# A graph and expert-bank block in one kernel: another order of the last chunks, and later loads of block three's weights

## The chip, the cores and the metric

The kernel runs on 1 core of one Trainium2 chip. Times are device microseconds (us) of one execution; before and after are compared by the median of several runs. The profiled execution is a single one, and its span (first to last instruction) is a little shorter than its own time.

## The reference

`x` has 1250 rows of 512 (1280 rows, 10 tiles of 128, when padded). Four blocks each add to it, each on a layernorm of `x`:

```python
x = x + L0_gnn(layernorm(x), edges)        # two graph convolutions with a gate
x = x + L0_ffn(layernorm(x))               # shared MLP and two banks of 8 routed experts
x = x + L1_gnn(layernorm(x), edge_weight)  # softmax-weighted graph, "block three"
x = x + L1_ffn(layernorm(x))               # "mix": gelu(x @ tril(W1).T + b1) @ tril(W2).T + b2
```

Block three: `M = x @ Wm + bm`, two weighted sums of `M` over the edges (outgoing and incoming), both together times `W1` plus `b1`, a layernorm with gamma and beta, relu, times `W2` plus `b2`, relu, and zero for nodes without an outgoing weight. The mix multiplies only the lower triangles of its two 512 x 512 weights.

## The kernel before, in words

Every engine has its own program, and they meet only in semaphores; an engine's instructions run in the order written. The order of the last two blocks is written out by hand, in four functions: `last_tensor`, `last_scalar`, `last_vector` and `last_sync`. All matmuls here are fp32.

**Experts (from L1893).** For each of 34 slots of 128 routed rows, TensorE turns the gathered rows (`turn_x`, L1976), multiplies them up (`up`, L1987), turns the gelu's result (`turn_h`) and multiplies down. ScalarE copies the turned rows out of PSUM (`save_x`, L2250) and takes the gelu. Between these, TensorE multiplies one-hot matrices of the edges into the weighted adjacency `A` (`graph.multiply`, `graph.products`; helper line L316), which VectorE builds and adds. At the first tile of the first bank (L2036 to L2041) the order on TensorE is `turn_x(0)`, `up(0)`, `turn_x(1)`, one batch of edge products, `turn_h(0)`, `up(1)`; ScalarE's is save_x(0), save_x(1), gelu(0), save_h(0).

**Hand-over to block three (L1915 to L1969, L2107 to L2132).** When the last expert rows are stored, POOL's queue gathers them back by row index: `back_first` for the first bank (done long before), then `back` for the second, ten indirect DMAs into a ring of four (L1927), each with a semaphore of its own, `got[t]`. SP's queue, free after the last store, loads `wm`, `w1` (l1_w1), `w2` (l1_w2) and `rows3` (gamma, beta and two biases as rows), all counted on `w3_in` (L1963 to L1966), and then waits for `lead` before `last_sync` loads the mix weights. In a loop over the ten row tiles VectorE adds the gathered rows to `X` (L2193 for the first bank, L2225 for the second), takes the statistics and norms; TensorE turns strips of `A` (`strip`, L2081), adds bias products (L2109), turns the normed tile (L2088) and multiplies by `wm` (`first_product`, L2096) and `w1` (L2104); ScalarE copies strips into `AT` (L2302), makes row sums (L2307), roots (L2319) and copies. TensorE waits for `w3_in` in the round t = 1.

**Block three and mix by chunks (`NC` = 5 chunks of 256 rows).** TensorE makes h1 of chunk c (`outgoing`, `incoming`), and then for the chunk before it `turn_h1`, `turn_hn`, `dense2`, and for the one before that `turn_x`. VectorE's `norm` norms h1 in PSUM (statistics, ScalarE's square root `root_h`, scale, gamma, beta, relu), `add` adds dense2's result to `X`, and `norm_x` takes the statistics of the new `X`, waits for ScalarE's root (`root_x`) and norms it for the mix. The mix of a chunk is `mix_up` (ten matmuls of a triangle in four strips, alternating between two PSUM banks, so that strip s waits for the gelu of strip s - 2), ScalarE's `gelu` of four strips into one of two `H` buffers, and `mix_down` (eight matmuls into two banks). VectorE adds the bias row (`add_bias`) and the product (`mix_add`), and SP stores the chunk. A square root and a gelu need different tables on ScalarE, so each switch between them has a table load.

PSUM sets part of the order: `dense2` and `mix_down` of even chunks use banks 5 and 6, `mix_down` of odd chunks banks 3 and 4, in which h1 and hn of block three are turned.

Of the kernel before, what the change touches and what calls it, by code (L numbers as in the profile page):

```python
# [26 lines left out]
P = 128  # L27
# [7 lines left out]
NC = NP // CH  # L35
# [36 lines left out]
NROW = _at  # L72
# [35 lines left out]
def build(nc, a, out, routed, expert_out):  # L108
    with ExitStack() as top:
# [286 lines left out]
        with ExitStack() as g1:  # L396
# [42 lines left out]
            with ExitStack() as ctx:  # L439
                RING, ON_ACT = 3, 3  # L440
# [722 lines left out]
        with ExitStack() as g2:  # L1163
# [3 lines left out]
            BANK_B = 2, 0  # L1167
# [332 lines left out]
            with ExitStack() as ctx2:  # L1500
# [9 lines left out]
                class Bank:  # L1510
# [39 lines left out]
                got = sems(ctx2, *(f"got{t}" for t in range(NT)))  # L1550
                (got_first, a_whole, w3_in, bias_mm, lead, tail, sums, turned, saved, act_saved, inv_step, valid_done, diags,
                 rows_mm, rows_saved) = sems(
                    ctx2, "got_first", "a_whole", "block3_w_in", "bias_mm", "lead_step", "tail_step", "row_sums", "a_turned",
                    "at_saved", "at_saved_act", "inv_step", "valid_done", "diags", "inv_rows_mm", "inv_rows_saved")
# [134 lines left out]
                def last_tensor(pe):  # L1689
# [21 lines left out]
                    pe.wait_ge(masked, 2 * KD)  # L1711
                    mix_up(pe, 0)

                    pe.wait_ge(out_step, OUTS * (NC - 1))
                    mix_down(pe, 0)
                    turn_hn(pe, NC - 1)
                    turn_x(pe, NC - 2)
                    mix_up(pe, 1)

# [3 lines left out]

                    pe.wait_ge(hnT_saved, NC)
                    mix_down(pe, 1)
                    turn_x(pe, NC - 1)
                    mix_up(pe, 3)

                    pe.wait_ge(out_step, OUTS * NC)
                    mix_down(pe, 2)  # L1730
                    mix_up(pe, 4)
                    mix_down(pe, 3)
                    mix_down(pe, 4)

                def last_scalar(act):
                    def root_h(c):
                        act.wait_ge(stat3, LNS * c + 2 * TPC)
                        act.activation(sd3[:, :], mv3[:, :, 1], ACT.Sqrt, bias=eps[:, 0:1]).then_inc(root3, 1)
# [24 lines left out]
                    with act.Fori(1, NC - 1) as c:  # L1763
# [3 lines left out]
                        save_x(c - 1)  # L1767
                    gelu(0)
                    root_h(NC - 1)
                    root_x(NC - 2)  # L1770
                    save_hn(NC - 1)
                    save_x(NC - 2)
                    gelu(1)
                    gelu(2)
                    root_x(NC - 1)
                    save_x(NC - 1)
                    gelu(3)
                    gelu(4)

                def last_vector(dve):  # L1780
# [41 lines left out]
                    def add(c):  # L1822
# [14 lines left out]
                        assert ch.n == OUTS  # L1837
                    def norm_x(c):

# [7 lines left out]
                        for j in range(TPC):  # L1847
                            dve.bn_aggr(mv4[:, j, :], st4[:, j, :]).then_inc(aggr4, 1)
                        dve.wait_ge(root4, c + 1)
                        dve.reciprocal(rstd4[:, :], std4[:, :]).then_inc(rstd_done4, 1)  # L1850
# [19 lines left out]
                    def chunk(c, before, x_before):  # L1870
                        norm(before)
                        outgoing_part(c)
                        if x_before is not None:
                            norm_x(x_before)
                        sum_parts(c)
                        add(before)
                    chunk(1, 0, None)
                    with dve.Fori(2, NC) as c:
                        chunk(c, c - 1, c - 2)
                    norm(NC - 1)  # L1880
                    norm_x(NC - 2)
                    add_bias(0)
                    mix_add(0)
                    add(NC - 1)
                    norm_x(NC - 1)
                    for c in range(1, NC):
                        add_bias(c)
                        mix_add(c)

# [43 lines left out]
                def _(sp):  # L1933
# [26 lines left out]
                    for j in range(ST - 3, ST):  # L1960
                        store(second_bank, j)
                    sp.wait_ge(second_bank.up_mm, ST)
                    sp.dma_start(wm[:, :, :], a["wm"].rearrange("(k p) f -> p k f", p=P)).then_inc(w3_in, 16)  # L1963
                    sp.dma_start(w1[:, :, :], a["l1_w1"].rearrange("(k p) f -> p k f", p=P)).then_inc(w3_in, 16)
                    sp.dma_start(w2[:, :], a["l1_w2"]).then_inc(w3_in, 16)
                    sp.dma_start(rows3[:, :], a["bias_rows"].to_broadcast([P, NROW])).then_inc(w3_in, 16)  # L1966
                    sp.wait_ge(second_bank.y_out, 16 * ST)
# [4 lines left out]
                def _(pe):  # L1972
# [63 lines left out]
                    turn_x(first_bank, 0)  # L2036
                    up(first_bank, 0, e0)
                    turn_x(first_bank, 1)
                    graph.products(pe, b_bank[0] + 1, BANK_B[0] - 1, (b_bank[0] + 1) % 2)
                    turn_h(first_bank, 0)  # L2040
# [77 lines left out]
                    for t in range(NT + 2):  # L2118
# [3 lines left out]
                        if t == 1:  # L2122
                            pe.wait_ge(w3_in, 64)
                        if 0 <= t - 2:
# [13 lines left out]

                    pe.wait_ge(rows_saved, 3)
                    last_tensor(pe)  # L2140

                @block.vector
                def _(dve):
# [98 lines left out]
                    for t in range(NT):  # L2242
                        after(dve, rows_mm, t - 7)
                        dve.tensor_scalar(diag[:, t % 8, :], ident[:, :], inv[:, t:t + 1], None, ALU.mult).then_inc(diags, 1)
                    dve.wait_ge(rows_saved, 3)
                    last_vector(dve)

# [154 lines left out]
```

## Time and profile before

| | before |
|---|---|
| median of 3 runs | 792.24 us (790.42 to 793.28) |
| profiled execution, its time | 790.7 us |
| its span | 788.8 us |
| mean granted TensorE clock | 0.983 of full |
| TensorE busy (matmul) | 725.0 us, 92% |
| VectorE busy | 510.3 us, 65% |
| ScalarE busy | 233.6 us, 30% |
| DMA, mean over the span | 94 GB/s |

A line of the timeline has the start, the length (both us), the engine, the line of the kernel, the operation, out<-in, the shape and the count of instructions merged into it; in brackets stands the idle time of the engine before it and what ended that. Matmul ends are modelled. An fp32 matmul appears as two instructions. PEclk is TensorE's granted clock as a share of full speed.

### The profile page before, as it was taken

What the parts mean: (1) busy time and instruction counts of PE and PEld (TensorE: products, weight loads), DVE (VectorE), ACT (ScalarE), POOL (GpSimd) and SP (SyncE); (2) the same over time, 40 slices, a digit from 0 to 9 for tenths busy, and PEclk for the clock granted to TensorE, in tenths of its full rate; (3) what the DMA queues carried; (4) which work ended last, traced back from release to release, by engine and by line L of the source; (5) the groups of instructions that cost most, each with busy time, mean ns of one, the idle gap of its engine ahead of it and who ended that gap; (6) DMA issues with size and microseconds to landing.
All of it is one profiled execution on the core that took longest, in us unless ns stands there. A gap on an engine that the chain in (4) does not pass through costs nothing.

```text
span 788.8 us, 13108 instructions
## 1 busy us (share of the span) xinstructions
PE 725.0 (92%) x4069; PEld 528.6 (67%) x4070; DVE 510.3 (65%) x1220; ACT 233.6 (30%) x469; POOL 82.6 (10%) x103
## 2 busy tenths in 40 slices
PE   3989998899999999698899999999999899999698
PEld 2545555685867888455577777677776578877565
DVE  5678887858030846568667787487784666277543
ACT  4511112611313311430022223322325566111440
POOL 8000000000000000617201000130001211000000
PEclk9999999999999999799999999999999899999999
DMA  9920000000030000654547634462223413000002
GB/s 308 405 110 1 1 1 2 1 0 1 1 130 1 1 0 1 208 210 187 208 154 254 207 107 145 124 208 83 80 85 98 147 38 107 1 0 0 27 27 78
DMA packets 39965, 73.82 MB, mean 94 GB/s; under 512 B 3600, under 2 KB 13652, under 8 KB 39659
## 3 DMA queue, kind: packets, MB, share of 16 engines
q1 hardware_dynamic: 35010, 57.18, 21.3%
q0 software_dynamic: 4496, 15.49, 5.8%
q8 instruction: 30, 0.49, 0.3%
q10 hardware_dynamic: 408, 0.50, 0.2%
q14 instruction: 21, 0.16, 0.1%
HBM read 47.65 MB, written 25.51 MB: 93 GB/s over the span
## 4 chain that ended last, share of the span: by engine, by line
PE 36%; DVE 5%; ACT 3%; issue 3%; DMA 2%; DVEq 1%; ACTq 0%
PE PS L1991 7%; PE PS L316 7%; PE PS L2006 6%; PE PS L1676 2%; PE PS L1685 2%; PE PS L2096 2%; PE PS L1980 2%; PE PS L1659 1%; PE PS L2104 1%; PE PS L1637 1%; PE PS L1628 1%; DMA back<-expert_out,slot 1%; PE PS L1999 1%; DMA xg<-routed 1%; PE PS L2109 1%
## 5 line engine op out<-in xcount | busy, mean ns | idle before, releaser
L316 PEld LDWEIGHTS PS<-hot_key_a,hot_w_a 128*128 128x128 bf16 x972 | 72.7, 98 | 29.8 <-issue 20.8
L316 PE MATMUL PS<-hot_key_a,hot_w_a 128*128 128x160 bf16 x972 | 87.6, 233 | 4.9 <-DVE A L273 2.1
L203 DVE TENSOR_TENSOR hot_w_a<-hot_src_a,part 128x768 bf16<-128x768 bf16 x162 | 85.6, 553 | 8.1 <-DVE hot_key_a L196 5.7
L417 PE MATMUL PS<-XT,w_gate 128*128 128x256 f32 x320 | 86.3, 393 | 0.0
L435 PE MATMUL PS<-w_gnn,XT 128*128 128x512 f32 x160 | 78.3, 615 | 2.1 <-DMA w_gnn<-in_gnn_w 2.1
L1991 PE MATMUL PS<-W,xgT 128*128 x272 | 67.4, 392 | 2.0 <-ACT xgT L2253 2.0
L2006 PE MATMUL PS<-W,hT 128*128 x136 | 65.3, 602 | 0.1
L417 PEld LDWEIGHTS PS<-XT,w_gate 128*128 128x128 f32 x320 | 55.6, 193 | 5.6 <-issue 1.4
L316 PEld LDWEIGHTS PS<-hot_key_c,hot_src_c 128*128 128x128 bf16 x324 | 26.1, 99 | 46.1 <-issue 20.7
L1991 PEld LDWEIGHTS PS<-W,xgT 128*128 128x128 f32 x272 | 49.9, 193 | 8.3 <-issue 2.7
L316 PE MATMUL PS<-hot_key_c,hot_src_c 128*128 128x160 bf16 x324 | 41.1, 236 | 8.5 <-DVE hot_key_c L196 7.6
L196 DVE TENSOR_TENSOR hot_key_a<-iota,key 128x960 bf16<-128x960 bf16 x54 | 35.4, 656 | 18.1 <-PE PS L316 11.1
L435 PEld LDWEIGHTS PS<-w_gnn,XT 128*128 128x128 f32 x160 | 28.4, 195 | 24.6 <-issue 22.0
L273 DVE TENSOR_TENSOR C<-C,PS 128x160 f32 x108 | 34.3, 317 | 14.6 <-PE PS L316 12.1
L786 PE MATMUL PS<-Cr,HP0hi 128*128 128x512 f32 (+1 forms) x120 | 41.7, 364 | 2.0 <-DVE HP0lo L637 2.0
L2257 ACT ACTIVATE h<-h 128x256 f32<-128x256 f32 x34 | 14.2, 417 | 97.2 <-DVE h L2153 94.3
L424 ACT ACTIVATE G<-PS,bcol 128x256 f32<-128x256 f32 x40 | 18.9, 473 | 77.0 <-PE PS L417 77.0
L786 PE MATMUL PS<-Cr,HP0lo 128*128 128x512 f32 (+1 forms) x120 | 41.2, 360 | 0.0
L786 PE MATMUL PS<-Cr,HP1hi 128*128 128x512 f32 (+1 forms) x120 | 40.8, 356 | 0.0
L786 PE MATMUL PS<-Cr,HP1lo 128*128 128x512 f32 (+1 forms) x120 | 40.5, 353 | 0.0
L747 ACT ACTIVATE XT<-mix 128x512 f32<-128x512 f32 (+1 forms) x24 | 12.7, 555 | 84.4 <-DVE mix L672 44.3
L273 DVE TENSOR_TENSOR A<-A,PS 128x160 f32 x108 | 34.0, 315 | 5.6 <-PE PS L316 4.5
(284 smaller groups left out, 1267.0 us busy)
## 6 DMA issues: line engine op xcount, KB each, us to landing
routed<-zeros SPq DMA_DIRECT2D x2, 4352.0 KB, 26.5
xg<-routed SPq DMA_DIRECT2D x34, 256.0 KB, 2.8
expert_out<-yo SPq DMA_DIRECT2D x34, 256.0 KB, 2.1
W<-in_W_sp SPq DMA_DIRECT2D x16, 512.0 KB, 8.5
X<-in_x SPq DMA_DIRECT2D x8, 512.0 KB, 6.3
W<-in_W_fq POOLq DMA_DIRECT2D x8, 512.0 KB, 5.1
W<-in_W_fq SPq DMA_DIRECT2D x8, 512.0 KB, 4.5
w_gnn<-in_gnn_w SPq DMA_DIRECT2D x2, 1024.0 KB, 14.7
```

What stands on the lines that cost most here:

```text
L196: return dve.tensor_tensor(to.rearrange("p r (m t) -> p r m t", t=2), iota[:, 0:n].rearrange("p (m t) -> p m t", t=2).unsqueeze(1).to_broa ...
L203: return dve.tensor_tensor(to.rearrange("p r (m t) -> p r m t", t=2), hot.rearrange("p r (m t) -> p r m t", t=2), pairs(part[:, m, :, :, : ...
L273: dve.tensor_tensor(window, window, self.bank(i, p)[:, 0:KW].rearrange("p (b w) -> p b w", w=W), ALU.add).then_inc(self.added, 1)
L316: mm = pe.matmul(self.bank(i, p)[:, 0:KW], rows[:, r, :], self.hot_key[:, p, r, :], start=(j == 0 and (s == 0 or not self.weighted)), stop ...
L417: m = pe.matmul(PS[4 + g % 2][:, 0:CH], w_gate[l][:, k, g * P:(g + 1) * P], XT[:, k, ds(c * CH, CH)], start=(k == 0), stop=(k == KD - 1))
L424: act.activation(G[:, g, ds(c * CH, CH)], PS[4 + g % 2][:, 0:CH], ACT.Sigmoid, bias=bcol[:, col:col + 1]).then_inc(gated, 1)
L435: m = pe.matmul(PS[6 + j][:, :], XT[:, k, t * P:(t + 1) * P], w_gnn[l][:, k, :], start=(k == 0), stop=(k == KD - 1))
L786: m = pe.matmul(PS[f][:, 0:n], part_of[:, s, f * P:(f + 1) * P], Cr[:, s, at:at + n], start=(s == 0 and i == 0), stop=(s == NT - 1 and i = ...
L1676: m = pe.matmul(PS[s % 2][:, 0:CH], wt[0][:, k, s * P:(s + 1) * P], XT[:, k, ds(c * CH, CH)], start=(k == 0), stop=(k == s))
L1685: m = pe.matmul(down_bank(c, j)[:, k * P:D], H[:, c % 2, k, j * P:(j + 1) * P], wt[1][:, k, k * P:D], start=(k == 0), stop=(k == KD - 1), ...
L1991: m = pe.matmul(PS[0][:, 0:FF], xgT[:, i, :], W1[k.b][:, ds(e * (KD * FF) + i * FF, FF)], start=(i == 0), stop=(i == KD - 1))
L2006: m = pe.matmul(PS[2][:, :], hT[:, f, :], W_down[k.b][:, ds(e * (2 * D) + f * D, D)], start=(f == 0), stop=(f == 1))
```

## The change

It has four edits.

1. In the last stretch the orders of TensorE, ScalarE and VectorE are written anew: on TensorE `mix_up(1)` follows `mix_up(0)`, and the later steps are placed differently; on ScalarE `gelu(1)` comes ahead of the roots of the last h1 chunk and the fourth x chunk, and `gelu(3)` ahead of `save_x` of the last chunk; on VectorE bias adds and `mix_add` calls are interleaved differently.
2. `norm_x` is cut into `stats_x` (statistics) and `norm_x` (root, reciprocal, norm). In the loop both stand together as before; at the end `stats_x(NC - 2)` and two bias adds come ahead of `norm(NC - 1)`.
3. SP waits for `got[0]` before it loads `wm` and `w1`, and for `got[RING]` (gather 4) before `w2` and `rows3`. The last two are counted on a semaphore of their own, `rows3_in`, for which TensorE and VectorE wait ahead of `last_tensor` and `last_vector`.
4. At the first expert tile the edge products come ahead of `turn_x(first_bank, 1)`.

```diff
--- before.py
+++ after.py
@@ -1548,9 +1548,9 @@
                 turned_x = in_graph("turned_x", [P, 2, KD, P])
                 diag = part_of_area(back_at + 2 * 4 * KD * D, back_at + BACK_SIZE)("diag", [P, 8, P])
                 got = sems(ctx2, *(f"got{t}" for t in range(NT)))
-                (got_first, a_whole, w3_in, bias_mm, lead, tail, sums, turned, saved, act_saved, inv_step, valid_done, diags,
+                (got_first, a_whole, w3_in, rows3_in, bias_mm, lead, tail, sums, turned, saved, act_saved, inv_step, valid_done, diags,
                  rows_mm, rows_saved) = sems(
-                    ctx2, "got_first", "a_whole", "block3_w_in", "bias_mm", "lead_step", "tail_step", "row_sums", "a_turned",
+                    ctx2, "got_first", "a_whole", "block3_w_in", "rows3_in", "bias_mm", "lead_step", "tail_step", "row_sums", "a_turned",
                     "at_saved", "at_saved_act", "inv_step", "valid_done", "diags", "inv_rows_mm", "inv_rows_saved")
                 ghot_ones, ghot_T, ghot = sems(ctx2, "gated_hot_ones", "gated_hot_T", "gated_hot_saved")
                 aggr, root, rstd_done, normed, x_turned, x_saved, mt_mm, mt_saved, m_mm, m_saved = sems(
@@ -1710,26 +1710,26 @@
 
                     pe.wait_ge(masked, 2 * KD)
                     mix_up(pe, 0)
+                    mix_up(pe, 1)
 
                     pe.wait_ge(out_step, OUTS * (NC - 1))
                     mix_down(pe, 0)
                     turn_hn(pe, NC - 1)
                     turn_x(pe, NC - 2)
-                    mix_up(pe, 1)
+
+                    pe.wait_ge(hnT_saved, NC)
+                    mix_down(pe, 1)
 
                     pe.wait_ge(out_added, TPC)
                     dense2(pe, NC - 1)
                     mix_up(pe, 2)
 
-                    pe.wait_ge(hnT_saved, NC)
-                    mix_down(pe, 1)
-                    turn_x(pe, NC - 1)
-                    mix_up(pe, 3)
-
                     pe.wait_ge(out_step, OUTS * NC)
                     mix_down(pe, 2)
+                    mix_up(pe, 3)
+                    turn_x(pe, NC - 1)
+                    mix_down(pe, 3)
                     mix_up(pe, 4)
-                    mix_down(pe, 3)
                     mix_down(pe, 4)
 
                 def last_scalar(act):
@@ -1766,15 +1766,15 @@
                         save_hn(c)
                         save_x(c - 1)
                     gelu(0)
+                    gelu(1)
                     root_h(NC - 1)
                     root_x(NC - 2)
                     save_hn(NC - 1)
                     save_x(NC - 2)
-                    gelu(1)
                     gelu(2)
                     root_x(NC - 1)
+                    gelu(3)
                     save_x(NC - 1)
-                    gelu(3)
                     gelu(4)
 
                 def last_vector(dve):
@@ -1835,7 +1835,7 @@
                             x_t = tile_of(X, TPC * c + j)
                             ch.mark(dve.tensor_tensor(x_t, x_t, y3[:, j, :], ALU.add))
                         assert ch.n == OUTS
-                    def norm_x(c):
+                    def stats_x(c):
 
                         dve.wait_ge(out_step, OUTS * c + OUTS)
 
@@ -1846,6 +1846,8 @@
                         dve.memset(idle[:, :], 0.0)
                         for j in range(TPC):
                             dve.bn_aggr(mv4[:, j, :], st4[:, j, :]).then_inc(aggr4, 1)
+
+                    def norm_x(c):
                         dve.wait_ge(root4, c + 1)
                         dve.reciprocal(rstd4[:, :], std4[:, :]).then_inc(rstd_done4, 1)
                         dve.wait_ge(rstd_done4, c + 1)
@@ -1871,21 +1873,29 @@
                         norm(before)
                         outgoing_part(c)
                         if x_before is not None:
+                            stats_x(x_before)
                             norm_x(x_before)
                         sum_parts(c)
                         add(before)
                     chunk(1, 0, None)
                     with dve.Fori(2, NC) as c:
                         chunk(c, c - 1, c - 2)
+                    stats_x(NC - 2)
+                    add_bias(0)
+                    add_bias(1)
                     norm(NC - 1)
                     norm_x(NC - 2)
-                    add_bias(0)
                     mix_add(0)
+                    add_bias(2)
+                    mix_add(1)
                     add(NC - 1)
+                    stats_x(NC - 1)
                     norm_x(NC - 1)
-                    for c in range(1, NC):
-                        add_bias(c)
-                        mix_add(c)
+                    add_bias(3)
+                    mix_add(2)
+                    add_bias(4)
+                    mix_add(3)
+                    mix_add(4)
 
                 block = ctx2.enter_context(nc.Block())
 
@@ -1960,10 +1970,12 @@
                     for j in range(ST - 3, ST):
                         store(second_bank, j)
                     sp.wait_ge(second_bank.up_mm, ST)
+                    sp.wait_ge(got[0], 16)
                     sp.dma_start(wm[:, :, :], a["wm"].rearrange("(k p) f -> p k f", p=P)).then_inc(w3_in, 16)
                     sp.dma_start(w1[:, :, :], a["l1_w1"].rearrange("(k p) f -> p k f", p=P)).then_inc(w3_in, 16)
-                    sp.dma_start(w2[:, :], a["l1_w2"]).then_inc(w3_in, 16)
-                    sp.dma_start(rows3[:, :], a["bias_rows"].to_broadcast([P, NROW])).then_inc(w3_in, 16)
+                    sp.wait_ge(got[RING], 16)
+                    sp.dma_start(w2[:, :], a["l1_w2"]).then_inc(rows3_in, 16)
+                    sp.dma_start(rows3[:, :], a["bias_rows"].to_broadcast([P, NROW])).then_inc(rows3_in, 16)
                     sp.wait_ge(second_bank.y_out, 16 * ST)
                     sp.wait_ge(lead, 2 * NT)
                     last_sync(sp)
@@ -2035,8 +2047,8 @@
                     e0, e1 = experts(first_bank, 0, 2, of_tile)
                     turn_x(first_bank, 0)
                     up(first_bank, 0, e0)
+                    graph.products(pe, b_bank[0] + 1, BANK_B[0] - 1, (b_bank[0] + 1) % 2)
                     turn_x(first_bank, 1)
-                    graph.products(pe, b_bank[0] + 1, BANK_B[0] - 1, (b_bank[0] + 1) % 2)
                     turn_h(first_bank, 0)
                     up(first_bank, 1, e1)
                     pe.wait_ge(w2_in, 16 * NE)
@@ -2120,7 +2132,7 @@
                             strip(t + AHEAD)
                             bias_product(t + AHEAD)
                         if t == 1:
-                            pe.wait_ge(w3_in, 64)
+                            pe.wait_ge(w3_in, 32)
                         if 0 <= t - 2:
                             second_product(t - 2)
                         if 0 <= t - 1 < NT:
@@ -2137,6 +2149,7 @@
                                           start=True, stop=True).then_inc(rows_mm, 1)
 
                     pe.wait_ge(rows_saved, 3)
+                    pe.wait_ge(rows3_in, 32)
                     last_tensor(pe)
 
                 @block.vector
@@ -2243,6 +2256,7 @@
                         after(dve, rows_mm, t - 7)
                         dve.tensor_scalar(diag[:, t % 8, :], ident[:, :], inv[:, t:t + 1], None, ALU.mult).then_inc(diags, 1)
                     dve.wait_ge(rows_saved, 3)
+                    dve.wait_ge(rows3_in, 32)
                     last_vector(dve)
 
                 @block.scalar
```

## Rows read from the trace of the kernel before

**Rows 1.** The page, busy time and share of the span of each engine

```profile
PE 725.0 (92%) x4069; PEld 528.6 (67%) x4070; DVE 510.3 (65%) x1220; ACT 233.6 (30%) x469; POOL 82.6 (10%) x103
```

**Rows 2.** The DMA view: issues, their size, and median us from issue to landing

```profile
rows<-in_bias_rows SPq DMA_DIRECT2D x1, 640.0 KB, 7.4
...
back<-expert_out,slot POOLq DMA_INDIRECT x10, 3.4
```

**Rows 3.** The timeline around the first gather, 609 to 626 us

```profile
609.08 0.43 SPq L1966 DMA_DIRECT2D rows<-in_bias_rows  x1
...
609.51 1.44 POOL L1927 DMA_INDIRECT back<-expert_out,slot  x1 [6.62 <-DMA expert_out<-yo]
...
613.93 0.75 DVE L2193 SCALAR_TENSOR_TENSOR X<-back_first,gate,X 128x512 f32<-128x512 f32 x1
...
616.28 1.05 ACT L2302 COPY AT<-PS 128x512 f32<-128x512 f32 x2
616.69 0.75 DVE L2225 SCALAR_TENSOR_TENSOR X<-back,gate,X 128x512 f32<-128x512 f32 x1 [2.01 <-DMA back<-expert_out,slot]
...
618.75 0.69 PE L2081 MATMUL PS<-ident,A 128*128 128x128 f32 x2 [2.27 <-DVE AT L2188]
...
625.94 2.05 PE L2096 MATMUL PS<-turned_x,wm 128*128 128x128 f32 x16
```

**Rows 4.** Windows: length, busy PE PEld DVE ACT POOL, PEclk, DMA share, GB/s

```profile
618.00:620.00 2.00, 1.25 (x3) 0.79 (x4) 1.96 (x8) 0.29 (x1) 0.65 (x1) 0.61 0.28 59
...
624.00:626.00 2.00, 2.00 (x6) 0.78 (x5) 0.41 (x2) 1.52 (x5) 0.00 (x0) 0.68 0.09 37
...
728.00:744.00 16.00, 11.67 (x57) 8.37 (x56) 9.70 (x30) 6.28 (x11) 0.00 (x0) 1.00 0.00 0
```

**Rows 5.** The timeline at the first expert tile, 399 to 402 us

```profile
399.64 0.77 PE L1980 MATMUL PS<-ident,xg 128*128 128x128 f32 x4
...
400.25 1.41 PE L316 MATMUL PS<-hot_key_a,hot_w_a 128*128 128x160 bf16 x18
...
400.93 0.42 ACT L2257 ACTIVATE h<-h 128x256 f32<-128x256 f32 x1
...
401.50 0.38 PE L1999 MATMUL PS<-ident,h 128*128 128x128 f32 x2
```

**Rows 6.** The timeline of the last stretch, 732 to 786 us

```profile
732.39 3.29 PE L1676 MATMUL PS<-AT,mix_w 128*128 128x256 f32 x14 [1.52 <-ACT H L1759]
...
736.20 1.28 ACT L1738 ACT_TABLE_LOAD   x1
...
736.33 4.55 PE L1685 MATMUL PS<-mix_w,H 128*128 128x512 f32 x16 [0.66 <-ACT H L1759]
...
737.50 0.30 ACT L1738 ACTIVATE sd<-mv,eps 128x2 f32<-128x2 f32 x1
...
739.85 0.29 DVE L1820 TENSOR_SCALAR hn<-hn 128x256 f32<-128x256 f32 x1
...
742.00 0.17 DVE L1850 RECIPROCAL rstd<-std 128x2 f32<-128x2 f32 x1 [0.36 <-ACT std L1747]
...
743.25 1.09 PE L1668 MATMUL PS<-ident,y 128*128 128x128 f32 x8 [2.15 <-DVE y L1854]
...
747.30 3.29 PE L1676 MATMUL PS<-AT,mix_w 128*128 128x256 f32 x14 [1.65 <-ACT H L1759]
...
754.58 1.29 DVE L1836 TENSOR_TENSOR X<-X,y 128x512 f32<-128x512 f32 x2
...
785.35 0.69 DVE L1866 TENSOR_TENSOR X<-X,PS 128x512 f32<-128x512 f32 x1 [1.47 <-PE PS L1685]
```

**Rows 7.** The chain of waits: start us, us, what

```profile
750.59 1.72 PE PS L1659 x4
...
768.04 4.32 PE PS L1685 x16
772.36 4.32 PE PS L1676 x20
```

## The prediction

> **What bounds the kernel now.** I read the page first, then the waits, then stretches of the timeline. TensorE is busy for 92% of the span [rows 1] and the chain that ended last runs mostly through it. So the diff can gain only where TensorE stands still, or where a late engine holds it up. The diff touches three such places, and I read each with the timeline.
>
> First, the hand-over from the experts to block three. Four weight loads go out on SP's queue, the last (`rows3`, 640 KB) at 609.08, and the first gather of `back` on POOL's at 609.51. The last load needs 7.4 us, to 616.5, and the first gather too lands only when VectorE starts on it at 616.69, 7.2 us after its issue; the median gather lands in 3.4 [rows 2, 3]. VectorE stood 2.01 us for it, since it was ready at 613.93 + 0.75 = 614.68. TensorE then waits 2.27 us for VectorE's copy of the strip (L2188), and its granted clock, full until 618, is near half from then to about 625 (0.61 in 618 to 620, 0.68 in 624 to 626) [rows 3, 4].
>
> Second, the first expert tile: `turn_x(first_bank, 1)` at 399.64, 18 edge matmuls, `turn_h` at 401.50 with no wait, because the gelu (400.93) was done under the edge matmuls [rows 5].
>
> Third, the last stretch from 729.4. TensorE has five `mix_up` and five `mix_down` of 4.32 us each [rows 7], and five waits: 1.52, 0.66, 2.15 and twice 1.65 us in brackets (the second of these at 764.76, in mix_up(3)) [rows 6]. A wait costs some 0.2 us more than its bracket, because matmuls overlap: the 14 steps of 0.216 from 732.39 would let the next start at 735.41, and it starts at 736.33, 0.92 later. So the five cost 1.7, 0.92, 2.4, 1.85 and 1.85, together 8.7 us. Three of them wait for a gelu behind a table load of 1.28 us (the one at 736.20 is like the others), one for a gelu on the strip just multiplied, one for the norm of x.
>
> **Part 1, loads behind the gathers.** No work is added. SP now waits for gather 0 before `wm` and `w1`, and for gather 4 before `w2` and `rows3`. Behind the waiting SP stand only the wait for `lead`, which ends with the last tiles, and the mix weights behind that, so it holds up nobody. Gather 0 then has the engines alone and lands between 3.4 (the median) and 7.2 us (as now) after 609.51; I take 4: the median, since most of the others had no large load beside them, and 0.6 for its long issue of 1.44. That is 613.5, ahead of 614.68, so all 2.0 us go. Of the moved loads, `wm` and `w1` go out by 614.2 and take at most the 7.4 us of the big load under full contention: 621.6. They share the engines with gathers 1 to 3, which VectorE wants only from 619 on. TensorE wants `wm` at 625.94 now [rows 3] and at 622.6 in my sum, so what hides them has 1 us left at worst; each us that they come after 622.6 is a us lost. `w2` and `rows3` wait for gather 4, which is issued near 616, and are wanted only in the chunks, over 40 us later.
>
> Step by step after 614.68: the strip copy is 2.0 earlier, so TensorE's 2.27 shrinks to 0.3. The root of tile 0 can't come before ScalarE's strip copies end at 616.28 + 1.05 = 617.33, which limits the next tile to 1.5 earlier. With the clock kept at full, a strip's two last transposes take 0.3 and not 0.69, and TensorE's transposes and bias product are out of the way, ScalarE's row sum and copies move up, and I get `first_product(0)` 3.4 and the second round of ScalarE 3.2 us earlier. The tiles behind it repeat one loop of fixed length, so the lead stays. I take **-3.2**: 2.0 for the wait, 1.2 for the clock. Bounds: 0 (the gather is slow for its own reasons) and -3.4.
>
> **Part 2, the swap at the first tile** (not in the change's title). The same matmuls, but `turn_x(1)` now comes behind the edge products. ScalarE's queue is save_x(1), gelu(0), save_h(0), so the gelu moves with the transpose. Edge products (1.25 without the overlap) 399.64 to 400.9, `turn_x` to 401.5; the gelu starts 0.52 after the transpose ends (400.41 to 400.93 now), so at 402.0, and `turn_h` 0.57 later, at 402.6 instead of 401.50. TensorE is the bound of the whole expert loop behind it, so this stays: **+1.1**. Bounds: 0 (taken up by some wait ahead) and +1.1 plus a clock episode like rows 4 in the new gap, which costs up to 3.
>
> **Part 3, the last chunks.** Times on before's axis from mix_up(0), ending at 735.41; its 1.7 stays.
> - mix_up(1) follows: first strip to 735.84; its second waits for the gelu for which mix_down(0) waited, until 736.33 (cost **0.5**). It ends at 740.2. mix_down(0) follows without a wait, to 744.5.
> - ScalarE ends gelu(1) at 741.0, loads the table for 1.28, and takes root_h(4) at 742.3 instead of 737.50, 4.8 later. The normed h, at 740.14 now, is there at 744.94. x's statistics used to stand between it and the reciprocal at 742.00 (1.86 us); they and two bias adds (1.28 each) now run on VectorE while it waits for the root, so they are free (VectorE done at 738.5, root 742.6). From the reciprocal to turn_x(3) it is 743.25 - 742.00 = 1.25, so turn_x(3) starts at 746.2. TensorE waits 0.45 for turn_hn and 1.0 for turn_x: **1.45**.
> - turn_x 0.89 (1.09 less the overlap), mix_down(1) to 751.4, dense2 1.72 [rows 7], mix_up(2) to 757.45 with its table long loaded. mix_down(2) has no other work in front of it now: **0.92**. add(4) ends 5.5 after dense2's start (747.30 + 14 steps = 750.3, to 754.58 + 1.29 = 755.87 now), so at 756.9: 1.4 to spare. What is late next is that add: VectorE takes it behind mix_add(1).
> - mix_up(3), turn_x(4), mix_down(3) and mix_up(4) run without waits, to 776.5: both table switches around root_x(4) take 1.28 + 0.3 + 1.28 after 758.2, to 761.1, and gelu(3) is wanted at 763.1.
> - mix_down(4) waits **0.92** for the last gelu and ends at 781.8, against 785.15 now (785.35 less 0.2).
>
> Waits afterwards: 1.7 + 0.5 + 1.45 + 0.92 + 0.92 = 5.5 against 8.7; by the two end times **-3.3**. The tail (add, store) stays; table switches stay five. Bounds: -4.0 (one of the 0.92 hidden) and -1.2 (third rival).
>
> **Sum.** -3.2 + 1.1 - 3.3 = -5.4. The profiled execution took 790.7 us (span 788.8), so it becomes 785.3. The median of the three runs is 792.24, 1.54 above it; on that scale I forecast **786.8**.
>
> **Rivals.**
> - *The gather is slow by itself.* It is the first one, with the longest issue. Against: the last load landed within 0.2 us of it, and every later gather is fast. Then -2.2: 790.0.
> - *The clock falls all the same* near 617. For: TensorE stands for 1.2 us near 620 in my sum. Part 1 is then -2.0: 788.0.
> - *Each table switch costs more than its load.* In the rows the first activation follows the load at once (736.20 + 1.28, root at 737.50), so nothing of it is in my sum. If each switch took 1.4 more, root_h(4) would be that much later and TensorE with it, and the switches around root_x(4) would miss gelu(3) by 0.7: part 3 is -1.2, in all 788.9. The Trainium skill has such a rule ("ScalarE: Activation LUTs", What ACT_TABLE_LOAD costs): about 1.38 us of draining beside the load, for every switch. By that rule the change is worth 2 us less; the trace disagrees, with 1.30 from load to root.
> - *The swap costs a clock episode.* For: the clock had just come back, and a gap of 1.1 is new. Up to +3 more: 789.8.
> - *Slower: the clock falls in the last stretch and stays low.* Place: the new wait of 1.45 near 745, with some 34 us of TensorE work behind it. At half clock each us loses half a us, so it eats the 5.4 and passes +0.3% (2.4 us) once it lasts over 15.6 us; for 20 us: 796.8. For: 2.27 us of standing near 617 came before a low clock. Against: that episode lasted some 7 us, and a wait of 2.15 us in this very stretch left the clock at 1.00 [rows 4, 6].
>
> **Chances.** Forecast 0.60, gather slow 0.10, clock near 617 0.13, switches 0.05, swap episode 0.08, slower 0.04. A measurement of this kernel tells about 0.3% (2.4 us) from no change; below 789.9 counts as faster. So faster 0.83, same 0.13, slower 0.04. The range runs from all the favourable bounds (-3.4, 0, -4.0: 784.8) to the slow gather (790.0), with a little for the runs' own spread: 784.8 to 790.2.
>
> **What would show it.** Right: gather 0 lands in about 4 us and VectorE's L2225 has no DMA wait; the granted clock stays at 1.00 from 617 to 626; `turn_h` near 402.6 with a wait of 1.1 in front; in the last stretch five waits of about 1.5, 0.3, 1.2, 0.7, 0.7 in brackets; the last L1866 some 5.4 earlier than 785.35. Wrong: L2225(0) still waits, `wm` makes TensorE wait near 622, `turn_h` does not move, or mix_down(2) waits for VectorE's L1836.

## The result, and the profile after

The kernel after takes 786.63 us in the median (784.12 to 788.09, 6 runs), the kernel before 791.85 beside it (790.42 to 797.16, 6 runs): a ratio of 0.9923 with a 95% interval of 0.9903 to 0.9944, faster by some 6.1 us. The profiled execution took 784.57 us (span 782.7), 6.1 less than before's. Forecast were 786.8 and -5.4. The interval is 1.6 us wide to either side, so that the median came within 0.2 us of the forecast is partly luck.

TensorE did no less work than in [rows 1]: 723.0 us against 725.0, in as many instructions. So the gain is standing time, and I looked for it in the places of the forecast. The page after:

```profile
PE 723.0 (92%) x4069; PEld 526.4 (67%) x4070; DVE 511.5 (65%) x1220; ACT 233.8 (30%) x469; POOL 82.7 (11%) x103
```

**The hand-over.** The timeline after, 610 to 624 us:

```profile
610.23 0.98 POOL L1937 DMA_INDIRECT back<-expert_out,slot  x1 [6.45 <-DMA expert_out<-yo]
...
613.70 0.40 SPq L1974 DMA_DIRECT2D wm<-in_wm  x1
...
614.82 0.75 DVE L2206 SCALAR_TENSOR_TENSOR X<-back_first,gate,X 128x512 f32<-128x512 f32 x1
...
615.48 0.75 DVE L2238 SCALAR_TENSOR_TENSOR X<-back,gate,X 128x512 f32<-128x512 f32 x1
...
617.54 0.44 PE L2093 MATMUL PS<-ident,A 128*128 128x128 f32 x2 [0.17 <-DVE AT L2201]
...
619.26 0.66 PE L2100 MATMUL PS<-ident,staged 128*128 128x128 f32 x4
...
621.84 0.44 PE L2093 MATMUL PS<-ident,A 128*128 128x128 f32 x2 [1.05 <-DVE AT L2201]
...
623.48 2.05 PE L2108 MATMUL PS<-turned_x,wm 128*128 128x128 f32 x16
```

SP waits for the first gather before it issues `wm`, so the gather had landed by 613.70; the trace has it land 3.4 us after its issue, against 7.2 [rows 3]. The delay is now with gathers that nobody waits for: the third to fifth, beside `wm` and `w1`, land in 5.1, 6.6 and 5.1 us (5.5, 4.9 and 3.3 before), and VectorE has no wait for a gather in the whole stage. VectorE goes from L2206 straight on to L2238: no bracket, where L2225 had 2.01. TensorE's wait ahead of the last part of the strip is 0.17 instead of 2.27. The windows of the same stretch (columns as in [rows 4]) have the full clock, where before had 0.61 and 0.68, and 0.50 between:

```profile
618.00:620.00 2.00, 1.86 (x9) 1.03 (x10) 1.58 (x5) 0.47 (x3) 0.00 (x0) 1.00 1.12 359
...
624.00:626.00 2.00, 2.00 (x20) 2.00 (x20) 2.00 (x8) 0.43 (x2) 0.67 (x1) 1.00 0.98 399
```

**The first expert tile**, in the timeline after:

```profile
399.07 1.63 PE L316 MATMUL PS<-hot_key_a,hot_w_a 128*128 128x160 bf16 x18
...
400.54 0.60 PE L1992 MATMUL PS<-ident,xg 128*128 128x128 f32 x4
...
401.66 0.42 ACT L2271 ACTIVATE h<-h 128x256 f32<-128x256 f32 x1
...
402.13 0.44 PE L2011 MATMUL PS<-ident,h 128*128 128x128 f32 x2 [0.99 <-ACT h L2271]
```

The gelu now comes behind the later transpose, and TensorE waits 0.99 us for it, where it waited for nothing in [rows 5].

**The last stretch**, in the timeline after:

```profile
729.96 8.01 PE L1676 MATMUL PS<-AT,mix_w 128*128 128x256 f32 x34 [1.52 <-ACT H L1759]
...
737.80 4.48 PE L1685 MATMUL PS<-mix_w,H 128*128 128x512 f32 x16
...
738.50 1.28 ACT L1738 ACT_TABLE_LOAD   x1
...
739.79 0.29 ACT L1738 ACTIVATE sd<-mv,eps 128x2 f32<-128x2 f32 x1
...
742.49 0.44 PE L1652 MATMUL PS<-ident,hn 128*128 128x128 f32 x2 [0.21 <-DVE hn L1820]
...
743.61 1.09 PE L1668 MATMUL PS<-ident,y 128*128 128x128 f32 x8 [0.67 <-DVE y L1856]
...
755.58 1.28 ACT L1747 ACT_TABLE_LOAD   x1
...
755.66 4.55 PE L1685 MATMUL PS<-mix_w,H 128*128 128x512 f32 x16 [0.61 <-issue]
...
756.88 0.30 ACT L1747 ACTIVATE std<-mv,eps 128x2 f32<-128x2 f32 x1
...
774.61 4.58 PE L1685 MATMUL PS<-mix_w,H 128*128 128x512 f32 x16 [0.57 <-ACT H L1759]
...
779.23 0.69 DVE L1868 TENSOR_TENSOR X<-X,PS 128x512 f32<-128x512 f32 x1 [1.47 <-PE PS L1685]
```

The first wait (1.52) is unchanged. The waits of 0.66, 2.15, 1.65 and 1.65 of [rows 6] are gone, and in their place stand 0.21, 0.67, 0.61 and 0.57. A group can hide a short wait: the 34 matmuls take 8.01, where 34 steps of 0.216 are 7.34 and the last one's tail adds 0.16 (the 20 from 750.57 on take 4.48 for 4.32). The 0.5 left over is the wait for a gelu ahead of mix_up(1)'s second strip.

I cut both profiles into four stages, each from one instruction's start to another's: A from `up(0)` to `turn_h(0)` of the first expert tile, B on to the first strip of block three, C on to the first `outgoing` product, D from `mix_up(0)` to the last mix_add.

| stage | before | after | difference | forecast |
|---|---|---|---|---|
| A, first tile | 5.20 | 6.34 | +1.14 | +1.1 |
| B, expert loop | 204.75 | 205.01 | +0.26 | 0 |
| C, hand-over | 65.87 | 62.56 | -3.31 | -3.2 |
| D, last stretch | 55.95 | 52.25 | -3.70 | -3.3 |

A starts at 396.30 and 395.79, C at 606.25 and 607.14, D at 729.40 and 726.98 (before and after). The stretch from the first `outgoing` to `mix_up(0)` is 57.28 in both. The four stages together are 5.6 us shorter, and the 0.5 us that is left comes ahead of A; neither it nor the 0.26 in B is explained.

### The profile page after: what moved, and what is told of

Read it like the earlier page. It is cut to its first block, busy times and chain, and to the rows that moved or that the text cites. A ratio compares the mean times of both kernels' runs of the same rounds, so it can differ in the third digit from the quotient of the medians.

```text
span 782.7 us, 13109 instructions
## 1 busy us (share of the span) xinstructions
PE 723.0 (92%) x4069; PEld 526.4 (67%) x4070; DVE 511.5 (65%) x1220; ACT 233.8 (30%) x469; POOL 82.7 (11%) x103
## 4 chain that ended last, share of the span: by engine, by line
PE 37%; DVE 5%; ACT 3%; issue 3%; DVEq 1%; DMA 1%; ACTq 0%
PE PS L2003 7%; PE PS L316 7%; PE PS L2018 6%; PE PS L1676 3%; PE PS L1685 2%; PE PS L2108 2%; PE PS L1992 2%; PE PS L1659 1%; PE PS L2116 1%; PE PS L1637 1%; PE PS L1628 1%; PE PS L2011 1%; PE PS L2121 1%; DMA xg<-routed 1%; DVE hot_key_a L196 1%
```

## The experiments

The three parts hardly touch each other, so the first four kernels take them one at a time or leave one out. Ratios are to the kernel before on the same chip, with 95% intervals. As us I give the ratio times 792.2.

### The three parts by themselves

**Only the loads later** (the waits on `got[0]` and `got[RING]` and the semaphore `rows3_in`).

> The kernel before with only the later loads of block three's weights. My theory (the four loads hold up gather 0, and the wait for it lets TensorE's clock fall): gather 0 lands in 3.4 to 4.5 us instead of 7.2, VectorE has no DMA wait, the granted clock stays at 1.00 from 616 to 626, and the last two blocks start 3.2 us earlier after the first strip: -3.2 us in the profile, a ratio near 0.996. Rival A (the gather is slow by itself): the wait of 2.0 us stays, 0 us. Rival B (the clock falls all the same): -2.0 us and a clock near 0.6 around 618 to 624.

Measured: 788.51 us (12 runs) against 792.64, ratio 0.9960 [0.9939, 0.9980], -3.2 us. VectorE's L2228 had no DMA wait. But the clock of this profile fell near 622 all the same, four us later than before (windows of this kernel):

```profile
622.00:624.00 2.00, 2.00 (x11) 1.59 (x10) 1.96 (x6) 0.00 (x0) 0.00 (x0) 0.69 0.99 384
624.00:626.00 2.00, 2.00 (x11) 2.00 (x11) 1.83 (x7) 0.06 (x1) 0.95 (x1) 0.50 0.33 104
```

Stage C was 64.1, so -1.8 to before's profile; against the 62.56 of after at full clock, the fall cost 1.5 here. So the wait goes for certain, and the fall of the clock not in every execution.

**Only the swap.**

```diff
-                    turn_x(first_bank, 1)
                     graph.products(pe, b_bank[0] + 1, BANK_B[0] - 1, (b_bank[0] + 1) % 2)
+                    turn_x(first_bank, 1)
```

> The kernel before with only the edge products put ahead of the second turn_x. My theory (the gelu of the first tile comes later with the transpose, and TensorE is the bound behind it): a wait of about 1 us ahead of turn_h, the next up product 1.1 us later, and all behind it 1.1 us later: +1.1 us, ratio 1.0014. Rival (taken up by a later wait): 0. Rival (a new clock episode in the gap): up to +4.

Measured: 793.07 (12 runs), ratio 1.0012 [0.9989, 1.0034], +1.0: too small for the interval. The profiles have it. From `up(0)` to `turn_h(0)`, both at full clock, this kernel needs 4.66 and the next one, without the swap, 3.61: +1.05.

```profile
398.43 1.99 PE L1991 MATMUL PS<-W,xgT 128*128 x8 [0.76 <-ACT xgT L2253]
...
403.09 0.44 PE L1999 MATMUL PS<-ident,h 128*128 128x128 f32 x2 [0.99 <-ACT h L2257]
```

Only the new order (next kernel), the same two groups:

```profile
397.90 1.99 PE L2001 MATMUL PS<-W,xgT 128*128 x8 [0.76 <-ACT xgT L2263]
...
401.51 0.38 PE L2009 MATMUL PS<-ident,h 128*128 128x128 f32 x2
```

The microsecond stays in the loop behind it. Six of the kernels in this document have the full clock at the first tile. From `up(0)` to the first strip of block three, the three with the swap need 209.5 to 209.8 us, the three without it 208.5 to 208.8.

**Only the new order of the last chunks** (edits 1 and 2).

> The kernel before with only the new order of the last chunks and the statistics apart. My theory (three of five waits of TensorE go or shrink, at the price of three short ones): from mix_up(0) to the last add 3.3 to 3.7 us shorter, ratio near 0.9955. Rival (each table switch costs 1.4 us more than its load): 1.2 us shorter. Rival (all of the change's gain is in the loads, and this moves only waits about): 0.

Measured: 788.0 (12 runs), ratio 0.9952 [0.9935, 0.9970], -3.8. Stage D was 52.2, C 67.15 with the wait of VectorE still at 1.29 and the clock at 0.50 from 620 to 628. The three ratios give -3.2, +1.0 and -3.8, together -6.0, and the whole change gives -6.1: the parts add, as far as intervals of some 1.5 us to either side of each can tell.

**After without the swap** (the two lines put back).

> The kernel after with the old order at the first expert tile, all else as it is. My theory: the 1.1 us of the swap come back, so it is 1.1 us faster than the kernel after, about 6.5 to 7 us under the kernel before in the profile, ratio 0.991 to 0.992. Rival (the swap costs nothing): as the kernel after, ratio 0.9923.

Measured: 784.59 (7 runs), ratio 0.9918 [0.9889, 0.9946], span 780.6, and `turn_h(0)` at 399.94 without a wait. The ratio differs from that of after by less than both intervals; the direct row, not this, carries the 1.1.

### What the loads did to the gather, and the clock

**Only `w2` and `rows3` late** (896 KB), `wm` and `w1` (768 KB) stay ahead of the gathers. One run.

> The kernel before with only w2 and rows3 (896 KB) behind gather 4; wm and w1 (768 KB) stay ahead of gather 0. A dose test. My theory (the bytes queued ahead set the landing of gather 0): it lands between 4.0 and 5.5 us after its issue instead of 6.5 to 7.2, VectorE's DMA wait is 0 to 0.5 us. Rival (the first gather is slow by itself, or any load ahead of it costs the full delay): 6.5 to 7.2 us still, wait 1.3 to 2.0 us.

Measured: 788.89, with before at 792.78. L2227 has no DMA wait although 768 KB went out ahead of the gather:

```profile
608.94 1.49 POOL L1927 DMA_INDIRECT back<-expert_out,slot  x1 [6.58 <-DMA expert_out<-yo]
...
613.40 0.75 DVE L2195 SCALAR_TENSOR_TENSOR X<-back_first,gate,X 128x512 f32<-128x512 f32 x1
...
614.07 0.75 DVE L2227 SCALAR_TENSOR_TENSOR X<-back,gate,X 128x512 f32<-128x512 f32 x1
```

So the gather's time grows with what stands beside it. By the trace it lands in 3.3 to 3.4 us alone (the eight kernels with all four loads late), in 4.0 with 768 KB ahead, and in 6.5 to 7.2 with all 1664 KB (the five kernels with early loads). That it is slow for being the first is refuted. The long issue comes with the loads too: 1.43 to 1.49 us in the kernels with loads ahead of it, this one included, and 0.98 to 0.99 in those without. Stage C is 62.6 here, as short as in after.

**Before, with 16 idle transposes in the gap.** They go to a free PSUM bank, ahead of the last part of strip 4, where TensorE waited 2.27 us; everything else is computed as before.

```diff
                             else:
+                                idle_turns({AHEAD: 16, AHEAD + 1: 0}.get(t, 0))
                                 after(pe, saved, t)
```

> The kernel before, with 16 idle transposes of the identity into a PSUM bank that nobody reads, on TensorE, in the gap ahead of the third part of strip 4 (L2081). The wait for the gather stays. My theory of the clock (the drop to half follows TensorE's standing still near 617): the granted clock stays at 1.00 until 626, first_product(0) comes about 1.2 us earlier against the first strip, ratio 0.9985. Rival (the wait alone makes the whole cost, the clock costs nothing on the path): 0 or +0.2 us. Rival (the clock falls at the next gap instead): the episode only moves.

Measured: 789.37 (12 runs), ratio 0.9977 [0.9955, 1.0000], -1.8. The clock stays full, though VectorE still waits 1.55 us for the gather:

```profile
618.00:620.00 2.00, 1.85 (x10) 1.02 (x10) 1.96 (x5) 0.03 (x1) 0.00 (x0) 1.00 0.44 131
...
624.00:626.00 2.00, 2.00 (x21) 2.00 (x20) 2.00 (x8) 0.81 (x3) 0.66 (x1) 1.00 0.04 8
```

From the first strip to `first_product(0)` it takes 17.5 instead of 19.7; 0.46 of that is the shorter wait, so some 1.7 are the clock: the 1.2 of my sum, seen by itself, and larger. Stage C is 63.70, only 1.14 more than after's, though the wait of 1.55 is still there.

One profile says little of how often the clock falls, but every run has its mean granted clock. In the 30 runs of before that stand beside the first four kernels, time goes with it by 0.60 us for each 0.001 (correlation -0.90; 0.61 and -0.82 over all 72 runs of before). The means over the runs:

| kernel | runs | mean clock |
|---|---|---|
| before | 30 | 0.9803 |
| only the swap | 12 | 0.9805 |
| only the order | 12 | 0.9805 |
| only the loads later | 12 | 0.9845 |
| before with 16 idle transposes | 12 | 0.9848 (before beside it 0.9796, 23 runs) |
| after | 6 | 0.9837 |

Swap and order leave the clock where it was; the later loads raise it by 0.0042, filling the gap by 0.0051. The slope is no price for that: it would give 2.5 and 3.1 us for the clock alone, and the ratios give 3.2 with the wait and 1.8.

Stage C of all the profiles says more. The four with early loads and no filler (before, only the swap, only the order, and the filler at the end further down) have 65.87, 65.34, 67.15 and 67.31, on average 66.4. The eight with late loads (all four or two) and no filler have 62.5 to 62.6 five times, and 64.1, 64.1 and 65.7: on average 63.35. That is 3.1 us less, for 3.2 forecast. With early loads and the gap filled it is 63.7. An estimate from these: the fall of the clock costs some 2.7 us on average with early loads and 0.8 with late ones, so the clock gives 1.9 of the 3.1, and the wait (1.6 on average in the four) 1.2.

### The last stretch

**After, with x's statistics behind `norm` again.**

> The kernel after with stats_x(3) moved behind norm(4), ahead of norm_x(3), as in the old order; all else as it is. My theory (the statistics stood between the normed h and turn_x(3), and are free ahead of it): turn_x(3) starts 1.6 to 1.9 us later, TensorE's wait ahead of it is 2.3 to 2.6 us instead of 0.67, and the end is 1.6 to 1.9 us later: ratio to the kernel before 0.9945. Since the root of x then also comes behind the norm, no more than that. Rival (the new order of TensorE makes the gain, and statistics are hidden anyway): as the kernel after.

Measured: 790.47 (10 runs), ratio 0.9972 [0.9944, 1.0001]. Timeline and windows of this kernel:

```profile
744.97 1.97 PE L1668 MATMUL PS<-ident,y 128*128 128x128 f32 x8 [2.62 <-DVE y L1856]
```
```profile
742.00:746.00 4.00, 1.38 (x7) 1.14 (x8) 3.56 (x10) 0.55 (x2) 0.00 (x0) 0.76 0.00 0
746.00:750.00 4.00, 4.00 (x10) 2.36 (x9) 1.31 (x3) 2.36 (x3) 0.00 (x0) 0.50 0.36 135
```

The wait ahead of turn_x(3) is 2.62 instead of 0.67, and behind it the clock falls to 0.50. Stage D is 57.1, 4.8 longer than after: 1.95 the wait, about as expected, and the rest the clock, which was not in my theory. By the ratios it is 3.9 us worse than after, as much as the whole order brings, though its interval is 2.3 us wide to either side. Edit 2, the small one, is thus not a detail.

**Before, with 18 idle transposes in the 2.15 us wait ahead of turn_x(3).**

> The kernel before with 18 idle transposes of the identity on TensorE in its wait of 2.15 us ahead of turn_x(3) (L1668), into the bank that turn_x fills next; the order of the last chunks is the old one. In the profiles so far the old order had its granted clock fall behind this wait in four of five executions, at a price of 0.2 to 2 us, and the new order never. Theory (the new order gains in part because it keeps the clock up): the clock stays at 1.00 from 740 to 750, the stretch from mix_up(0) to the last add takes 55.9 us, and the median is 1 to 1.5 us below the kernel before: ratio 0.998 to 0.9987. Rival (the clock here is worth nothing in the median): ratio 1.000.

Measured: 792.15 (12 runs) against 792.11, ratio 0.9994 [0.9975, 1.0013]. The clock was full from 722 to 762 and D 55.9, as in the profile of before, which had no fall there. In the four other profiles with the old order the clock fell around that wait, and D is 56.1, 56.5, 57.9 and 58.0. From that I had concluded that it costs before 1 to 1.5 us in the median. The runs neither show nor exclude it: the mean clock rises by 0.0022, the time by the ratio falls by 0.5 us, and the interval runs from -2.0 to +1.0, with the 0.998 to 0.9987 of the theory inside it.

**After, with mix_down(1) and mix_down(3) cut in two**, their second halves put where TensorE waits 0.61 and 0.57 (VectorE's `mix_add(1)` is cut likewise).

```diff
-                    mix_down(pe, 1)
+                    mix_down(pe, 1, (0,))
...
                     mix_up(pe, 2)
+                    mix_down(pe, 1, (1,))
...
-                    mix_down(pe, 3)
+                    mix_down(pe, 3, (0,))
                     mix_up(pe, 4)
+                    mix_down(pe, 3, (1,))
```

> The kernel after with the second half of mix_down(1) behind mix_up(2), and the second half of mix_down(3) behind mix_up(4) (VectorE's second add of chunk 1 goes behind norm_x(4)). My theory (two of the waits that the new order made, 0.61 and 0.57 us in brackets, are there because mix_down follows its own mix_up with nothing between): both vanish, 1.2 to 1.8 us earlier end, ratio to the kernel before 0.990. Rival (mix_down(2) then waits for VectorE's add of chunk 4, which is only 1.4 us ahead): only the second goes, 0.6 to 0.9 us.

Measured: 781.26 (4 runs), ratio 0.9874 [0.9839, 0.9908]. Both waits are gone, as halves of two products merge into groups of 24 without a bracket:

```profile
750.05 6.63 PE L1685 MATMUL PS<-mix_w,H 128*128 128x512 f32 x24
...
768.20 6.64 PE L1685 MATMUL PS<-mix_w,H 128*128 128x512 f32 x24
```

D is 50.56, 1.7 shorter than after. By the ratios it is 3.9 below after, more than the stage explains. The profile shows where more can come from: at the first expert tile its clock is full and `up(0)` takes 1.99 us, where after had a low clock and 3.49, so that A is 4.66 here and 6.34 there. That is another execution, not the edit, and I take the 1.7.

**After, with the gelu table loaded early.** The last round of ScalarE's loop is written out, and one gelu of a single column stands ahead of save_x(2), so that the load runs while ScalarE waits for TensorE.

```diff
-                    with act.Fori(1, NC - 1) as c:
+                    with act.Fori(1, NC - 2) as c:
...
+                    save_hn(NC - 2)
+                    act.activation(marked[:, 0:1], eps[:, :], ACT.Gelu)
+                    save_x(NC - 3)
```

> The kernel after with ScalarE's last loop round peeled and a gelu of one column put ahead of save_x(2), so that the table for gelu(0) loads while ScalarE waits for turn_x(2). Theory (the load is the whole price of a switch, and copies need no table of their own): no table load behind save_x(2), the first gelu starts at once, TensorE's wait of 1.52 us in mix_up(0) falls to 0.2 or less, the end comes 1.3 us earlier: ratio to the kernel before near 0.9907. Rival (a copy switches the table back, or a switch costs a further 1.4 us): nothing gained, ratio 0.9923.

Measured: 785.33 (6 runs), ratio 0.9913 [0.9885, 0.9942]. The wait of 1.52 is gone, and mix_up(0) and mix_up(1) are one group of 40:

```profile
728.18 1.28 ACT L1771 ACT_TABLE_LOAD   x1
...
731.18 1.08 ACT L1752 COPY AT<-PS 128x512 f32<-128x512 f32 x2 [1.51 <-PE PS L1668]
731.20 9.49 PE L1676 MATMUL PS<-AT,mix_w 128*128 128x256 f32 x40
...
732.14 1.03 ACT L1759 ACTIVATE H<-PS,bcol 128x256 f32<-128x256 f32 x2
```

D is 50.75, 1.5 shorter than after. The times don't show it: the ratio is 0.001 below that of after, well inside the interval, and this profile had the clock at 0.50 from 620 to 630 (C 65.7). The copies at 731.18 stand between the early gelu and the first real one, which has no load before it. The Trainium skill says why ("ScalarE: Activation LUTs", Table sets: the hidden batching unit): cheap functions such as copy are in every set. The trace agrees, with copies at 731.18 and the gelu at 732.14 and no load between them.

**After with all three: no swap, early table, halves.**

> The kernel after without the swap at the first expert tile, with the early table and with the halves of mix_down(1) and mix_down(3) put apart. Theory (the terms add): -1.1 for the swap, -1.3 for the table, -1.7 for the halves against the kernel after, so about 4 us under it: ratio to the kernel before 0.986 to 0.988. Rival (they overlap): as the kernel after with the halves apart alone, 0.990 by its profile.

Measured: 779.4 (5 runs), ratio 0.9851 [0.9821, 0.9881], -11.8 us. D is 49.07, 3.2 shorter than after: the 1.7 and the 1.5 add. By the ratios it is 5.7 us below after, where I had put 4; the intervals allow either.

**The same with idle transposes in the two gaps of the hand-over** (6 and 8).

> The same with 6 idle transposes ahead of turn_normed(0) and 8 ahead of the third part of strip 5, in TensorE's waits of 0.84 and 1.05 us, to keep the clock up in the hand-over. Theory (the clock falls there in some executions, after which the stage is up to 1.5 us longer): the stage from the first strip to block three's first product takes 62.6 us or a little less with the clock at 1.00, and the median is 0 to 1 us under the one without. Rival (the idle work delays the chain): 0.3 to 1 us slower.

Measured: 781.29 (6 runs), ratio 0.9862 [0.9833, 0.9890]. The clock is full from 612 to 630, C is 62.5 instead of 64.1, and the profile 0.4 us shorter; the intervals cover each other, so no gain is shown.

## Why the prediction was right

**The wait for the gather: its cause is right, and shown; its size was put too high.** Every kernel with late loads (of two or of all four) has VectorE pass from the first bank's rows to the gathered ones without a bracket; every one without has a wait for the DMA of 1.29 to 2.01. The rival that the gather is slow by itself fell with the half-dose kernel. I had allowed 4 us for the gather, 0.6 of it for a long issue; it took 3.4, with a short one. `wm` took 5.5 us where I had allowed 7.4, and nobody waited for it. But the bracket of 2.01 was not worth 2.0 us: at full clock a wait of 1.55 (the filled gap) makes stage C 1.14 longer than none (after), which with the 0.46 makes some 1.6 for before's wait, an estimate. The next tile could come only 1.5 earlier because of ScalarE's copies, as the prediction itself has it.

**The clock, 1.2 us: right in direction, too small, and too certain.** In before's profile the fall cost some 1.7, so that the two terms of part 1 were off by about 0.4 and 0.5 in opposite directions, and their sum of 3.2 (3.31 in these profiles) owes something to luck. I wrote that the clock stays full. It did in after's profile; in the profiles of the eight other kernels with late loads it fell in some window of the hand-over in six (not in the one with filler there, nor in the one with the statistics behind). What a fall costs depends on where it lands: C is 62.6 with an early one (0.72 and 0.50 from 616 to 620, after without the swap), the same as at full clock, 64.1 with one at 622 to 626, and 65.7 with 0.50 from 620 to 630. The mean of stage C over the profiles supports the sum. The rival "the clock falls all the same" was thus half right: its mechanism occurs, at a price of 0 to 3.2 us by the execution, and on average it does not cancel the gain.

**The swap, +1.1: right.** +1.14 in after, +1.05 alone, with the wait of 0.99 where I had put 1.1, and it stays to the end of the expert loop. That it is +1.1 in the times is not shown by any ratio, only by the stages. The clock episode of the rival did not come, neither in after nor alone.

**The order, -3.3: -3.7 measured.** The brackets were forecast as about 1.5, 0.3, 1.2, 0.7, 0.7; they are 1.52, (inside the group of 34) about 0.5, 0.21 and 0.67, 0.61, 0.57. The 0.4 us that the forecast missed is spread. Shifted by the 2.42 us between the two mix_up(0), mix_down(1) was forecast for 744.68 and starts at 744.54, mix_down(2) for 755.95 and starts at 755.66, and mix_down(4) for 775.0 and starts at 774.61: about a tenth too much at each wait, since I took a 0.92 for each where the bracket then was 0.66 and now is 0.61 and 0.57.

**Table switches: the load and nothing more.** Root_h(4)'s load starts at 738.50 and the root at 739.79, 1.29 later; root_x(4)'s at 755.58 and the root at 756.88, 1.30 later. Part 3 came out larger than I forecast with the load alone, not 2 us smaller. The rule of the Trainium skill ("ScalarE: Activation LUTs", What ACT_TABLE_LOAD costs) of 1.38 us of draining beside each load is not what these rows show.

**The slower rival** wanted a low clock in the last stretch behind the new wait. None of the seven profiles with the statistics ahead of `norm` has one there, from 738 to 754. The kernel with the statistics behind does, and there the wait is 2.62: the mechanism exists, at a longer wait than the change leaves.

## What to carry to other kernels

When a load is moved, look at what shares the DMA engines with it: here 1.7 MB of weights that lay unused for 14 to 76 us after landing delayed one 256 KB gather that VectorE wanted at once. Making the loads wait for it cost nothing, because the gathers that they now delay are not yet wanted. Judge an edit of the order by the brackets in front of the bounding engine, one by one, and cut large steps in halves to fill the ones that stay: in the stage's length the halves gave back 1.7 us for brackets of 0.61 and 0.57, the early table 1.5 for one of 1.52. A product moved ahead of a transpose can cost a wait further on, 1.05 us here: put first what another engine's queue waits for. And before a difference between two profiles is given to an edit, look whether the clock fell at the same places in both.

## What the runs showed of the hardware

- How long the granted clock is at 0.50 (1.2 GHz) differs between executions of one and the same program: 30 runs of before have mean clocks of 0.976 to 0.985, and that goes with most of their spread in time (correlation -0.90). It fell behind waits of TensorE of 1.55 to 2.62 us. But in the kernel with only the late loads it fell at 622 with no bracket above 1.05 in the 10 us in front, and in after without the swap at 616, where TensorE had been busy for all of 608 to 614 and for 1.70 of the 2 us from 614.
- The first expert tile is another such place. Eight of the 14 profiles have a low clock there, and from `up(0)` to `turn_h(0)` takes 5.2 us in them and 3.6 in the others (without the swap; 6.3 and 4.7 with it).
- Behind a gap filled with idle transposes the clock was full in the one profile of each of three kernels. Without the filler it fell at that place in four of four profiles (hand-over, early loads), four of five (last stretch, old order) and six of eight (hand-over, late loads). A better time is shown by one of the three at most (0.9977, its interval ending at 1.0000).
- A low clock can cost nothing: with 0.72 and 0.50 from 616 to 620 the hand-over was as long as at full clock (62.58 and 62.56), and two more profiles with a fall at 616 have 62.58.
- An indirect gather of 256 KB landed 3.3 to 3.4 us after its issue alone, 4.0 with 768 KB of loads ahead of it on another queue, and 6.5 to 7.2 with 1664 KB.
